# Constant products on TensorE in three waits ahead of the main loop of an adjacency-masked attention layer

### What is the reference?

```python
h = jnp.maximum(_layernorm(x, axis=-1), 0.0)
q = h @ Wq.T + bq
k = key @ Wk.T + bk
v = value @ Wv.T + bv
scores = (q @ k.T) / 4096 ** 0.5
s = scores * adj
s = jnp.where(jnp.abs(s) < 1e-05, -1e9, s)
out = x + softmax(s, axis=-1) @ v @ Wm.T + bm
```

### Which lines change?

A helper issues float32 products of two constant tiles, `ones` (all ones) and `ident` (the identity), each 128 x 128; nothing reads their results. 16 of them stand ahead of the wait for the weight Wm and write bank 7. 34 stand at tile 3 and 12 at tile 16, ahead of the wait for the largest key square, and write columns 384 to 511 of bank 0. The 34 come with a wait for all four counts of `s_alo`, the 12 with a wait for the first `s_kscale`.

```diff
@@ -555,7 +555,13 @@
 
         @block_.tensor
         def _(pe):
+            def keep_busy(to, count):
+
+                for _ in range(count):
+                    nc.tensor.matmul(to, ones, ident, start=True, stop=True)
+
             pe.wait_ge(s_const, 2)
+            keep_busy(bank[7][:, 0:P], 16)
             pe.wait_ge(s_wm, 16)
             for i in range(DT):
                 for j in range(DT):
@@ -658,6 +664,11 @@
                         project(0, f)
                 for g in range(2):
                     if i == KEY_TOP[g]:
+                        if g == 0:
+                            pe.wait_ge(s_alo, DT)
+                        else:
+                            pe.wait_ge(s_kscale, 1)
+                        keep_busy(bank[0][:, 384:512], (34, 12)[g])
                         pe.wait_ge(s_kcol, g + 1)
                         nc.tensor.matmul(bank[0][0:1, 0:P], top_col[:, 1 + g:2 + g], ident, start=True, stop=True
                                          ).then_inc(s_kcolT, 1)
```

### What did one profiled run look like?

The page is one execution under the profiler, slowest core; times in us unless marked ns, Lnnn a source line. Parts: engine busy times, 40 slices in busy tenths (PEclk is TensorE's granted clock), DMA queues, the critical chain, the costliest instruction groups (busy, mean ns, idle before and its releaser), DMA issues.

```text
span 1554.3 us, 19277 instructions
## 1 busy us (share of the span) xinstructions
PE 1496.1 (96%) x7194; PEld 721.1 (46%) x7194; DVE 1146.9 (74%) x1949; ACT 685.9 (44%) x869; POOL 117.4 (8%) x103
## 2 busy tenths in 40 slices
PE   7886899999999999999999999999999999999998
PEld 3443444555544555555454443444444444444443
DVE  5666588887879778787887565777777777777774
ACT  3355545555555544554554333333333333333332
POOL 0102200000001000000001000111101111011100
PEclk9888999999999999999999999999999999999999
DMA  9359818677775768677674988666666666676654
GB/s 356 124 167 257 202 52 211 175 163 178 181 199 143 196 175 210 156 176 186 165 190 131 300 236 259 173 170 175 173 173 173 173 173 173 173 172 173 173 123 108
DMA packets 425392, 282.31 MB, mean 182 GB/s; under 512 B 363601, under 2 KB 363601, under 8 KB 425042
## 3 DMA queue, kind: packets, MB, share of 16 engines
q1 hardware_dynamic: 425298, 281.07, 69.2%
HBM read 147.86 MB, written 42.99 MB: 123 GB/s over the span
## 4 chain that ended last, share of the span: by engine, by line
PE 84%; DVE 5%; DMA 5%; SPq 3%; issue 2%; ACT 1%; POOL 0%; DVEq 0%; ACTq 0%
PE bank L730 40%; PE bank L672 35%; PE bank L642 5%; DMA arena<-arena 2%; SPq L349 1%; PE bank L635 1%; DMA arena<-in_L_gnn_key_dram 1%; SPq L427 1%; PE bank L569 1%; PE bank L582 1%; DMA arena<-k_scr 1%; DVE arena L1069 1%; DVE arena L1054 1%; DVE arena L1048 0%; DMA arena<-in_L_gnn_Wm_dram 0%
## 5 line engine op out<-in xcount | busy, mean ns | idle before, releaser
L730 PE MATMUL bank<-arena 128*128 128x512 f16 x3072 | 707.6, 381 | 7.2 <-DMA arena<-arena 7.2
L672 PE MATMUL bank<-arena 128*128 128x512 f16 x2688 | 624.5, 380 | 3.9 <-DMA arena<-k_scr 3.3
L730 PEld LDWEIGHTS bank<-arena 128*128 128x128 f16 x3072 | 301.3, 98 | 373.4 <-DMA arena<-arena 8.9
L672 PEld LDWEIGHTS bank<-arena 128*128 128x128 f16 x2688 | 262.8, 98 | 317.9 <-DVE arena L1262 5.3
L908 ACT ACTIVATE arena<-arena 128x1024 f32<-128x1024 f32 x128 | 134.9, 1054 | 406.8 <-DVE arena L1277 406.8
L916 ACT ACTIVATE arena<-arena,neg_max 128x2048 f32<-128x2048 f32 x64 | 128.0, 2000 | 133.1 <-DVE neg_max L1296 133.1
L1277 DVE SCALAR_TENSOR_TENSOR arena<-arena,c_all 128x1024 f32<-128x1024 f32 x128 | 168.2, 1314 | 19.2 <-DVE arena L1254 3.2
L1289 DVE CUSTOM_DVE_ANT_0 arena<-arena 128x1024 f32<-128x1024 f32 x128 | 158.6, 1239 | 19.1 <-DVE arena L1286 1.0
L1304 DVE SCALAR_TENSOR_TENSOR arena<-arena 128x1024 f16<-128x1024 f32 x128 | 155.9, 1218 | 4.0 <-ACT arena L930 4.0
L1250 DVE SCALAR_TENSOR_TENSOR arena<-bank,inv_qk,arena 128x512 f32<-128x512 f32 x64 | 48.0, 750 | 138.1 <-PE bank L672 138.1
L930 ACT ACTIVATE arena<-arena 128x1024 f16<-128x1024 f32 x128 | 134.2, 1048 | 11.6 <-DMA arena<-arena 10.6
(11 more groups left out here) (163 smaller groups left out, 894.5 us busy)
## 6 DMA issues: line engine op xcount, KB each, us to landing
arena<-in_adj_dram SPq DMA_DIRECT2D x64, 1024.0 KB, 6.2
q_scr<-arena SPq DMA_DIRECT2D x16, 896.0 KB, 5.8
arena<-q_scr SPq DMA_DIRECT2D x16, 896.0 KB, 5.7
arena<-in_L_gnn_value_dram SPq DMA_DIRECT2D x8, 1024.0 KB, 14.3
arena<-in_x_dram SPq DMA_DIRECT2D x16, 512.0 KB, 4.9
arena<-in_L_gnn_key_dram SPq DMA_DIRECT2D x8, 1024.0 KB, 8.0
arena<-in_L_gnn_key_dram SPq DMA_DIRECT2D x32, 256.0 KB, 3.3
o_scr<-arena SPq DMA_DIRECT2D x32, 256.0 KB, 3.0
```

The source lines that it names most:

```text
L672: ins = nc.tensor.matmul(bank[target][:, :], q7[b % 2][:, hq, qo, f * P:(f + 1) * P], k7[u][:, :, ko, hk, f, :], start=(first and i == 0), ...
L730: last = nc.tensor.matmul(bank[O_BANK + r][:, :], pT[j % 2][:, hp, q % 2 * 4 + k, :], v16[:, t, hv, :], start=(t == 0 and i == 0), stop=(t ...
```

### What were the times without the change?

| | before |
|---|---|
| median of 3 runs | 1553.18 us (1549.17 to 1555.71) |
| the profiled execution, its own time | 1556.06 us |
| its span | 1554.3 us |
| TensorE busy over the span | 1496.1 us (96%) |
| VectorE / ScalarE busy | 1146.9 us (74%) / 685.9 us (44%) |
| TensorE busy, 70 to 80 us; granted clock | 3.87 of 10 us; 0.89 |
| TensorE busy, 80 to 90 us; granted clock | 7.82 of 10 us; 0.60 |
| TensorE busy, 140 to 150 us; granted clock | 6.86 of 10 us; 0.81 |
| TensorE busy, 260 to 340 us; granted clock | 80 of 80 us; 1.00 |

### Faster or slower?

About level: a run takes 0.48% more time than it did.

The changed kernel took 1562.31 us (median of 9 runs, 1560.03 to 1565.13) against 1555.63 us for the kernel before on the same chips (9 runs, 1549.17 to 1560.42). The ratio is 1.0048, with a 95% interval of 1.0034 to 1.0062: slower by about 7.5 us. (The ratio is taken from all runs and not from the two medians, which differ by 6.7 us.) The profiled executions have spans of 1559.6 and 1554.3 us; single executions scatter by some microseconds, so the places of the loss are better read inside the two traces than from the two spans.

A forecast was written before the change was run, and what follows sets the result against it. TensorE was taken as busy without a gap behind 240 us, so only that stretch's start counts. Start -0.5, tile 3 +6.5 and tile 16 0 sum to +6 us, 1559 us, 8 times in 10 between 1553 and 1564.

The forecast's parts named there:

- the wait swallows the idle time: Tile 3: bank 0's last reader ends 0.14 us before the real product starts, so the 34 products come behind, taking 10 us.
- What follows runs at full speed: Tile 3, behind the 34 products: transposes and twelve products run at full speed, about 3 us less; net 6.5 us later.
- The key scale and the serial transposing DMAs: From tile 3 on: key jobs follow one another on one queue, so the delay is carried to 240 us.
- The 16 products at the start: Start, ahead of Wm: 16 transposes take 1.8 instead of 3.4 us, ScalarE's copies hide part, about 0.5 us gained.
- The 12 at tile 16: Tile 16: twelve fast products, 2.6 us, fit into the 3.15 us wait; savings end in a wait for VectorE, so zero.
- The rival: Key jobs have slack against DMA transfers, and the higher clock at start and tile 16 gains 1-2 us: 1552 us; no separate chance.
- The sum, 6 us: Whole kernel: -0.5 at the start, +6.5 at tile 3 and 0 at tile 16 make +6 us, 1559 us.
- the term of tile 3: Tile 3: 10 us of products less about 3 us paid back, written down as net 6.5 us later.

### Why was the prediction right?

The change makes the kernel 7.5 us slower, a ratio of 1.0048 (1.0034 to 1.0062); 1559 us was forecast, 1562.3 measured. The ratio lies just inside "within 0.5%", which had a chance of 0.65; its interval reaches into "slower by over 0.5%". The main cause is the group of 34 constant products at tile 3, together with the wait ahead of it for `s_alo`, which counts VectorE's four reads of banks 0 to 3. With that group alone left out the kernel took as long as before (ratio 1.0003, 0.9989 to 1.0018), and with all products kept but the wait cut from four counts to one, too (0.9993, 0.9975 to 1.0011). So products alone do not cost the time; the wait for all four counts puts them behind the last reader of banks 0 to 3, which ends within 0.2 us of the moment at which the real work may go on. From there each one delays the real work: 17 in place of 34 gave 1.0022 (1.0008 to 1.0036).

- *TensorE idles for 8.3 us here, but the wait swallows the idle time and the products come behind it; 12 slow and 22 fast ones take 10 us.* Right. They began at 81.89 us, behind 8.15 us of idle time, and took 10.16 us. The first 4.8 us or so were at a granted clock of 0.50 (1.2 GHz) with 0.44 us a product, the rest at 2.4 GHz with 0.22 us.
- *What follows runs at full speed, 3 us are paid back, net 6.5 us later.* Right in kind, a little small: the transposes and the twelve products behind the 34 were finished 6.95 us later than before. The payback was 2.8 us: 3.4 us from the real product to the next stage, in place of 6.2. The forecast's own terms, 10 us less about 3, make 7 and not the 6.5 that it wrote down; 7 is what the trace shows. The page "TensorE: Matmul & The Clock Gate" of the Trainium skill says in Part 1 that "the default state is throttled, and activity releases the throttle"; in this trace the clock did rise under products that nobody reads, at about 86.7 us, 4.8 us after they began.
- *The key scale and the serial transposing DMAs carry the delay to 240 us.* Right in the main. The scale taken from the largest key square starts the key jobs, which split and transpose the keys one after another. Their first transposing DMA started 6.95 us later, and the gapless stage, from about 240 us on, in which TensorE is busy nearly without a break, 5.96 us later. With 17 products in place of 34 the time at tile 3 was 6.18 us less the payback of 2.8, so 3.4 us, and the ratio of 1.0022 is 3.4 us of the kernel: no slack takes a delay of that size. In between the delay was not constant: it grew to 9.2 us at 171 us, and then 2.1 us went because TensorE's idle time shrank from 2.64 to 0.51 us and 1.1 us because the work behind it ran at full speed. This was not foreseen. It may be the scatter of single executions: TensorE's idle time ahead of the two tiles there adds up to 2.3 to 4.5 us in the eight traces, in no order of the delay, and the trace before is one of the two with the most.
- *The 16 products at the start gain 0.5 us, since ScalarE's copies hide the rest.* The local gain was of that size but did not reach the end. The transposes took 1.91 in place of 3.40 us; then the next weight's transfer (10.10 us) ended the wait, and not ScalarE, and that weight's product began 0.6 us earlier. At tile 3, where VectorE waits for the key's own transfer, 0.2 us was left, and with the 16 and the 12 as the only products in the kernel the ratio was 1.0003: no gain that could be measured.
- *The 12 at tile 16 fit into the wait of 3.15 us and gain nothing.* In the changed kernel they did not quite fit. With the delay from tile 3 the wait there was only 2.0 us, the 12 took 2.8 us, and the real product came about 0.7 us late. With the 34 left out they fitted, with 1.84 us to spare. A gain was not measured in either.
- The rival, slack in the key jobs together with a higher clock, would have given 1552 us. It is refuted: the delay at the first transposing DMA reached the gapless stage but for 1 us, and 17 products cost about half of what 34 did.

The sum, 6 us, was below the 7.5 measured, but the interval of the ratio (5.3 to 9.6 us of 1555.6) does not exclude it. That the two traces differ by just 6.0 us at the gapless stage is partly luck: the term of tile 3 was 0.5 us too small, the gain of 0.5 us at the start was not there in the end, and a recovery near 177 us that nobody foresaw made up for both.

### What carries over to other kernels?

Idle time ahead of an instruction can be filled only by work that is free to start when the idle time starts. Before putting filler there, look up what its own operands and target wait for: here the bank chosen for a result that nobody reads had its last reader at the far end of the gap, and a wait for one count in place of four, which is enough for that bank, took the whole loss away (though it brought no gain either). And price the payback: between 1.2 and 2.4 GHz it is at most half of the slow time that follows, here 2.8 of 6.2 us. Filler that overran the gap by 9.8 us lost 7 us at that place; filler that overran it by 2.5 us, with the early wait, came out even. Behind it, a serial chain passed most of the loss on, 6.0 of 7.0 us.

### What did the runs show of the hardware that was not expected?

- The clock can fall under running products. With the earlier wait TensorE was idle for only 1.85 us, had worked again for 0.8 us, and the granted clock then fell to 0.50, from about 75.1 to 78.5 us, while TensorE was busy all through. So filler that follows closely on real work is no assurance of the full clock for itself; it was high again for what came after.
- It does so in some executions and not in others. All eight traces have a gap of 1.96 to 1.97 us a few tiles behind tile 3. In seven of them the twelve products behind it took 2.75 us. In one (the change without the 16) the granted clock fell to 0.50 at about 112.4 us, 1.4 us after work had begun again, and they took 4.44 us.
- The granted clock in the rows reads 1.00 for the first 40 us, while durations show the lower level: 16 transposes took 3.40 us, against 1.91 us when products ran ahead of them, and in one execution the weight loads were 0.86 us apart until 15.5 us and 0.43 us apart from then on. Early in a kernel, go by the durations.
